# End of attention in a five-stage macaron block: two chunks routed beside it, the last sums and the last projection moved

## The chip, the cores and the metric

The kernel runs on one core of one Trainium2 chip. The metric is the device time of one execution in microseconds; smaller is better. The core's engines each work through their own instruction queue in order and wait for one another by semaphores: TensorE (PE) for matrix products and transposes into PSUM, VectorE (DVE), ScalarE (ACT), GpSimd (POOL), and SyncE (SP), which issues most DMAs.

## The reference

`x` has 2048 tokens (2 batches of 1024) of width 128, float32. Six residual steps follow one another, each on a layer norm of x:

```
x = x + 0.5 * L0_ffn(ln(x))     # 8 experts, top 2, gelu, hidden 256, 2 shared
x = x + L0_attn(ln(x))          # a decaying mix over time
x = x + 0.5 * L0_ffn(ln(x))
x = x + 0.5 * L1_ffn(ln(x))     # 16 experts, silu, hidden 64, shared 256
x = x + L1_attn(ln(x))          # softmax attention, 8 heads of 32
x = x + 0.5 * L1_ffn(ln(x))
```

What bears on the change is the last attention and the last feed-forward stage. The router of `L1_ffn`:

```
scores = sigmoid(x @ gate_weight.T)               # 16 experts in 4 groups
group_scores = (two best of each group).sum(-1)   # 2 best groups are kept
topk_idx = top 4 of scores in the kept groups
w = scores[topk_idx] / (sum + 1e-20) * 2.5
```

The attention: `softmax(q k^T / sqrt(32)) v` for every head, the heads joined, then `@ Wo.T`, added to x.

## The kernel before, in words

The stages have names in the code: F0a, A0, F0b, F1a, A1 (the softmax attention), F1b. x stays in SBUF. A feed-forward stage works on four chunks of 512 tokens; chunks 0 and 1 are the first batch, 2 and 3 the second.

**A feed-forward chunk** (`main`, one function of that name per engine). An FFN1 chunk has ten units: two shared ones and eight of two experts each. A unit is an up projection on PE (`up`, three matmuls, since float32 factors are split in a high and a low part), silu on ScalarE, a multiplication by the gate on VectorE (`gated`; PE spreads the gate over partitions, `gate`), the split of the result on ScalarE and GpSimd, and a down projection on PE (`down`, three matmuls into bank 5 of PSUM). `down` lags four units behind `up`; in the last four steps the first units of the next chunk start. `finish` transposes the result, and VectorE adds it to x.

**Routing a chunk** is a chain of named steps over the engines, hung beside the units of the chunk before: `stats` (VectorE: mean and variance), `rs` (GpSimd: power -0.5), `norm` (VectorE), `tr` (PE: transpose), `xh` and `xl` (ScalarE and VectorE: split), `router` (PE: three matmuls), `lg` (ScalarE: copy), `lt` (PE: transpose back), `sg` (ScalarE: silu, from which the sigmoid is had by a division), `rank`, `order`, `pair`, `comb`, `parts` (VectorE: small operations on 64 columns that end in the gates, `csplit`), `ct` (PE: transpose) and `ce` (ScalarE: copy). Dictionaries say beside which unit each step stands (`GATES1`, `READ1`, `BESIDE_LAST`). For the first chunk of a stage the small intermediate arrays of routing lie in SBUF, for the others in the PSUM bank R_BANK (`in_sbuf`, `routing`).

**The attention A1** has 64 units (`UNITS`) in eight phases of eight; a phase is 512 queries of four heads, a unit 128 keys of them. PE computes four score tiles (L1090) and ScalarE their exponentials (L1408, into one of two buffers in turn); PE weights the values of the unit before (L1102, bank 4). GpSimd adds the exponentials of two units, a pair (`add_pair`, L730), and PE sums the result over the keys with a matrix of ones (`prob_sums`, L1112, bank 5) in the next odd unit. ScalarE may write unit n+2's exponentials over unit n's only when GpSimd has read them. While a phase runs, PE and VectorE compute the maxima of the next one (L1053, L1871), in five of its units five tiles each; at its end the negated maxima go as rows by DMA into the operand of the next phase's scores. Phase 7, units 56 to 63, has no next one. `invert` (the reciprocal of the last phase's sums, in six parts) and `divide` stand on VectorE beside the phase that follows.

**At the end of A1** before the change: in units 52 to 63 the steps of `BESIDE_LAST` route F1b's chunk 0 whole and read chunk 1 (up to `lg`). Its `ct0` stands on PE behind unit 61, and everything behind it in PE's queue waits with it. GpSimd sums the last pair like the others (L730), PE adds it up, ScalarE copies sums and values out, VectorE inverts 512 columns in one instruction (`invert(PHASES - 1, 0, 1)`, L1892) and divides. PE meanwhile runs F1b's first four up projections (`first_units`), then `proj_out(1)` (L1138: the output projection of the second batch, 32 passes), waits until VectorE has added it to x (L1932), and only then enters F1b's chunks, the first two in a hardware loop. Chunk 1's gates are routed beside chunk 0.

The queues: PE, VectorE and ScalarE keep the order in which the code calls the steps; there is no planner in this part. SP only waits for each finished chunk and stores it.

## Time and profile before

| | us |
|---|---|
| median of 3 runs | 851.49 (850.89 to 852.92) |
| profiled execution, its own time | 846.65 |
| its span, first to last instruction | 844.9 |
| busy: PE, VectorE, GpSimd, ScalarE | 739.8, 579.3, 528.0, 521.1 |
| mean granted clock of PE | 0.943 |

The profiled execution is 4.8 us shorter than the median of the runs. In rows, "idle before" in square brackets is the time that the engine stood still ahead of an instruction, and the arrow names what ended it. PE's granted clock is 1.00 at 2.4 GHz and 0.50 at 1.2 GHz; a value between is a mean. The attention A1 ends at about 754 us.

### The profile page before, as it was taken

What the parts mean: (1) busy time and instruction counts of PE and PEld (TensorE: products, weight loads), DVE (VectorE), ACT (ScalarE), POOL (GpSimd) and SP (SyncE); (2) the same over time, 40 slices, a digit from 0 to 9 for tenths busy, and PEclk for the clock granted to TensorE, in tenths of its full rate; (3) what the DMA queues carried; (4) which work ended last, traced back from release to release, by engine and by line L of the source; (5) the groups of instructions that cost most, each with busy time, mean ns of one, the idle gap of its engine ahead of it and who ended that gap; (6) DMA issues with size and microseconds to landing.
All of it is one profiled execution on the core that took longest, in us unless ns stands there. A gap on an engine that the chain in (4) does not pass through costs nothing.

```text
span 844.9 us, 11565 instructions
## 1 busy us (share of the span) xinstructions
PE 739.8 (88%) x3404; PEld 462.5 (55%) x3439; DVE 579.3 (69%) x1519; ACT 521.1 (62%) x911; POOL 528.0 (62%) x461
## 2 busy tenths in 40 slices
PE   3899998753799999989987699999998999778897
PEld 2677776532577776666665344444444443236665
DVE  5647358799865465577678777786876878746763
ACT  3887886421587887866652266566564565754665
POOL 5789797511498886866672064565664666745666
PEclk9899999865799999999996599999999999989999
DMA  9100030000000000000006610070070030000000
GB/s 238 35 0 0 1 124 1 1 0 0 1 1 0 0 1 1 0 2 0 1 0 138 138 26 2 2 150 2 0 151 2 2 126 2 1 1 1 12 13 25
DMA packets 20089, 25.34 MB, mean 30 GB/s; under 512 B 5788, under 2 KB 14408, under 8 KB 19784
## 3 DMA queue, kind: packets, MB, share of 16 engines
q1 hardware_dynamic: 18744, 24.60, 11.5%
q8 instruction: 24, 0.39, 0.2%
q10 hardware_dynamic: 1264, 0.14, 0.1%
q14 instruction: 25, 0.20, 0.1%
q0 software_dynamic: 32, 0.00, 0.0%
HBM read 8.35 MB, written 3.67 MB: 14 GB/s over the span
## 4 chain that ended last, share of the span: by engine, by line
PE 56%; DVE 26%; ACT 6%; issue 5%; POOL 3%; DMA 1%; ACTq 0%; SPq 0%; DVEq 0%; POOLq 0%; another core or an unknown queue 0%
PE ps L1090 7%; PE ps L1102 6%; PE ps L1053 6%; PE ps L747 6%; PE ps L748 5%; PE ps L749 5%; PE ps L836 4%; PE ps L839 4%; PE ps L837 4%; PE ps L1112 3%; DVE mc L1871 3%; DVE hb L1691 3%; DVE mc L1866 2%; DVE xn L1527 2%; PE ps L828 1%
## 5 line engine op out<-in xcount | busy, mean ns | idle before, releaser
L664 POOL TENSOR_TENSOR qst<-hb,qst 128x512 fp32r<-128x512 f32 x144 | 187.3, 1305 | 64.0 <-ACT qst L1244 61.4
L1408 ACT ACTIVATE hb<-ps 128x512 f32<-128x512 f32 x256 | 142.1, 598 | 89.9 <-PE ps L1090 73.0
L1244 ACT ACTIVATE qst<-hb 128x512 fp32r<-128x512 f32 x240 | 151.1, 630 | 60.5 <-DVE hb L1691 59.6
L1691 DVE TENSOR_TENSOR hb<-hb,ps 128x512 f32<-128x512 f32 x192 | 130.1, 685 | 74.5 <-ACT hb L1235 35.1
L1871 DVE TENSOR_REDUCE mc<-ps 128x1 f32<-128x512 f32 x224 | 139.8, 677 | 42.4 <-PE ps L1053 42.3
L664 POOL TENSOR_TENSOR kst<-hb,qst 128x512 fp32r<-128x512 f32 x96 | 124.6, 1307 | 45.9 <-ACT qst L1244 45.3
L730 POOL TENSOR_TENSOR acc<-hb 128x512 f32<-128x512 f32 x65 | 82.6, 1288 | 95.4 <-ACT hb L1408 95.4
L1235 ACT ACTIVATE hb<-ps,b1T 128x512 f32<-128x512 f32 x160 | 109.8, 687 | 22.9 <-PE ps L749 22.3
L1090 PE MATMUL ps<-qst,kst 98*128 98x512 f32 x256 | 111.1, 448 | 6.3 <-DMA qst<-mt 3.5
L1090 PEld LDWEIGHTS ps<-qst,kst 98*128 98x128 f32 x256 | 48.2, 192 | 89.3 <-ACT hb L1408 58.0
L837 PE MATMUL ps<-qst,kst 128*128 128x512 f32 x240 | 95.2, 397 | 0.0
L1053 PE MATMUL ps<-kst,qst 96*128 96x512 f32 x224 | 88.0, 421 | 0.6 <-DVE mc L1871 0.3
L747 PE MATMUL ps<-xh,qk 128*128 128x512 f32 (+1 forms) x160 | 78.6, 491 | 4.2 <-issue 3.7
L730 POOL TENSOR_TENSOR hb<-hb 128x512 f32<-128x512 f32 x42 | 53.5, 1292 | 39.5 <-ACT hb L1408 39.5
L1102 PE MATMUL ps<-hb,v_sb 128*32 128x512 f32 x512 | 68.9, 611 | 0.0
L836 PE MATMUL ps<-qst,kst 128*128 128x512 f32 x160 | 64.6, 404 | 1.3 <-DVE hb L1691 1.2
L748 PE MATMUL ps<-xh,qk 128*128 128x512 f32 (+1 forms) x160 | 63.9, 399 | 0.0
L749 PE MATMUL ps<-xl,qk 128*128 128x512 f32 (+1 forms) x160 | 63.7, 398 | 0.0
L1235 ACT ACTIVATE hb<-ps 128x512 f32<-128x512 f32 x80 | 47.4, 594 | 20.7 <-PE ps L749 20.5
L1697 DVE SCALAR_TENSOR_TENSOR x<-ps,x 128x512 f32 (+1 forms) x16 | 11.1, 691 | 62.6 <-PE ps L850 62.6
L1053 PEld LDWEIGHTS ps<-kst,qst 96*128 96x128 f32 x224 | 43.1, 192 | 19.1 <-DVE mc L1871 13.3
L837 PEld LDWEIGHTS ps<-qst,kst 128*128 128x128 f32 x240 | 46.2, 193 | 10.1
(297 smaller groups left out, 1392.4 us busy)
## 6 DMA issues: line engine op xcount, KB each, us to landing
qst<-qk SPq DMA_DIRECT2D x48, 128.0 KB, 2.4
kst<-qk SPq DMA_DIRECT2D x48, 128.0 KB, 2.4
ffn_split<-qst SPq DMA_DIRECT2D x1, 1920.0 KB, 6.0
qst<-ffn_split SPq DMA_DIRECT2D x1, 1920.0 KB, 8.0
x<-in_L_attn_x_dram SPq DMA_DIRECT2D x2, 512.0 KB, 6.4
hb<-in_L_ffn_w_dram SPq DMA_DIRECT2D x1, 1024.0 KB, 7.7
out_dram<-x SPq DMA_DIRECT2D x4, 256.0 KB, 2.3
ffn_split<-kst SPq DMA_DIRECT2D x1, 640.0 KB, 9.1
```

Of the source, the lines that this page charges most:

```text
L664: nc.gpsimd.tensor_tensor(hidden_lo[u % SLOTS], hslot(S, u, True), hidden_hi[u % SLOTS].bitcast(F32), ALU.subtract).then_inc(hid_lo, 1)
L730: nc.gpsimd.tensor_tensor(pair_sum(pair, j), first[:, j, :], second[:, j, :], ALU.add).then_inc(A1.sm, 1)
L747: mm(out_ap, hi, rh, start=start, stop=False)
L837: mm(ps[:, Y_BANK, :], lo[:, c], hidden_hi[u % SLOTS], start=False, stop=False)
L1053: mm(ps[:, BANK_OF["half", p, i], :], qst[g][0:KROWS, qc, j, k * P:(k + 1) * P], kst[g][0:KROWS, j, half * CH:(half + 1) * CH], start=True ...
L1090: mm(ps[:, at % SC_BANKS, :], kst[g][0:ROWS, j, kt * P:(kt + 1) * P], qst[g][0:ROWS, qc, j, :], start=True, stop=True).then_inc(A1.sc, 1)
L1102: last = mm(ps[HD * j:HD * j + HD, 4, :], vv[:, b * KT + kt, c:c + HD], probs_of(at)[:, j, :], start=(kt == 0), stop=(kt == KT - 1))
L1235: A(hslot(S, u, u < f.NS), ps[:, U_BANKS[u % 3], :], f.act, bias=b1T[:, c:c + 1] if f.gelu else 0.0).then_inc(S.actd, 1)
L1244: A(hidden_hi[u % SLOTS], hslot(S, u, True), ACT.Copy).then_inc(hid_hi, 1)
L1408: A(probs_of(G * UN + n)[:, j, :], ps[:, at % SC_BANKS, :], ACT.Exp, scale=HD ** -0.5).then_inc(A1.ex, 1)
L1691: V.tensor_tensor(hslot(S, u, True), hslot(S, u, False), ps[:, G_BANKS[f.gate(u) % 2], :], ALU.mult).then_inc(S.gated, 1)
L1871: V.reduce_max(mc[:, k, i % 2:i % 2 + 1], ps[:, BANK_OF["half", p, i], :], AX.X).then_inc(A1.mxr, 1)
```

## The change

Eight edits belong together:

- `in_sbuf` holds only for gelu stages, so all FFN1 chunks keep the routing's intermediates in PSUM.
- For F1b's chunks 0 and 1, `sg` is an exponential of the negated logit, and the sigmoid is 1 / (1 + e).
- Both chunks are routed beside the attention. The statistics stand in units 46 and 47, the rest from unit 54 to 63; only `ct1` and `ce1` stand later. Keys of the new `BESIDE_LAST` count from unit 48. `BANK_LAST` gives the transposes, routers and normalisations PSUM banks (7, 6 and 3) that the maxima leave.
- GpSimd's `pow` for both stands behind pair 23 instead of pairs 26 and 28.
- GpSimd leaves out the last pair; `last_pair` on PE multiplies the exponentials of both units by ones directly.
- ScalarE no longer copies the last sums; VectorE takes the reciprocal from PSUM.
- The output projection of the second batch is cut in two halves (`out_last`), beside units 5 and 7 of F1b's chunk 0; the additions follow in units 6 and 8, and the reading of chunk 2 (`stats2` to `lg2`) from unit 7 on. PE waits for the reciprocal (`A1.inv`) before it enters the chunk.
- F1b's four chunks are written out one after the other, without a loop.

The core of the diff (the other hunks pass `S` or a bank through the helpers, and make the same calls on each engine):

```diff
+        def in_sbuf(S, n):
+            return S.ffn.gelu and isinstance(n, int) and n == 0
...
-        BESIDE_LAST = {4: ("stats0",), 7: ("norm0",), 8: ("tr0", "xh0", "xl0"), 9: ("router0", "lg0", "stats1"),
-                       10: ("lt0", "sg0"), 11: ("rank0", "order0", "norm1"), 12: ("pair0",),
-                       13: ("comb0", "parts0", "ct0", "ce0"), 14: ("tr1", "xh1", "xl1"), 15: ("router1", "lg1")}
+        BESIDE_LAST = {-2: ("stats0",), -1: ("stats1",), 6: ("norm0",), 7: ("norm1", "tr0", "xh0", "xl0"),
+                       8: ("router0", "lg0", "tr1", "xh1", "xl1"), 9: ("lt0", "sg0", "rank0"), 10: ("order0", "pair0"),
+                       11: ("comb0", "parts0", "router1", "lg1"), 12: ("ct0", "ce0", "lt1", "sg1"), 13: ("rank1",),
+                       14: ("order1", "pair1"), 15: ("comb1", "parts1")}
+        BANK_LAST = {("tr", 0): R_BANK, ("tr", 1): 3, ("router", 0): T_BANK, ("router", 1): 3, ("norm", 0): R_BANK,
+                     ("norm", 1): T_BANK}
+        BEHIND_LAST = {4: ("ct1", "ce1"), 5: ("out0",), 6: ("add0",), 7: ("out1", "stats2"), 8: ("rs2", "add1"),
+                       10: ("norm2",), 12: ("tr2", "xh2", "xl2"), 13: ("router2", "lg2")}
...
+                    if S is F1B and places is GATES1 and at and at[1] == 1:
+                        continue
...
+        def following(n):
+            return tuple((F1B, n + k) if n + k < NCH else None for k in (1, 2))
...
-            for pair in range(PAIRS):
+            for pair in range(PAIRS - 1):
                 add_pair(pair)
-                if pair == PAIRS - 6:
-                    pow_ln(F1B, 0)
-                if pair == PAIRS - 4:
-                    pow_ln(F1B, 1)
-            ffn(F1B)
+                if pair == PAIRS - 9:
+                    pow_ln(F1B, 0, 0)
+                    pow_ln(F1B, 1, 1)
+            main(F1B, 0, (F1B, 1), None, lambda u: run_named(BEHIND_LAST.get(u, ()), {"rs": pow_ln}, F1B))
+            for n in range(1, NCH):
+                main(F1B, n, *following(n))
...
+            def out_last(S, h):
+                pe.wait_ge(A1.ao, 2 * NG * NB)
+                if h:
+                    pe.wait_ge(A1.xu, QC + h)
                 ao = seq[:, 0:2 * T].rearrange("p (g t) -> p g t", g=NG)
-                for t in range(KT):
+                for t in range(TT):
+                    c = slice((h * TT + t) * P, (h * TT + t + 1) * P)
                     for g in range(NG):
-                        last = mm(ps[:, 6 + t // TT, (t % TT) * P:(t % TT + 1) * P], ao[:, g, t * P:(t + 1) * P],
-                                  a1o[:, g, :], start=(g == 0), stop=(g == NG - 1))
+                        last = mm(ps[:, R_BANK, t * P:(t + 1) * P], ao[:, g, c], a1o[:, g, :], start=(g == 0), stop=(g == NG - 1))
                 last.then_inc(A1.pj, 1)
-                pe.wait_ge(A1.xu, 2 * b + 2)
+            def last_pair():
+                for j in range(HG):
+                    mm(ps[HD * j:HD * j + HD, 5, :], ones[:, :], probs_of(UNITS - 2)[:, j, :], start=False, stop=False)
+                weighted_sums(UNITS - 1)
+                for j in range(HG):
+                    last = mm(ps[HD * j:HD * j + HD, 5, :], ones[:, :], probs_of(UNITS - 1)[:, j, :], start=False, stop=True)
+                last.then_inc(A1.pv, 1)
...
-            weighted_sums(2 * PAIRS - 1)
-            prob_sums(PAIRS - 1)
+            last_pair()
             pe.wait_ge(f1_kept, 64)
             first_units(F1B)
-            proj_out(1)
-            ffn(F1B)
+            pe.wait_ge(A1.inv, PHASES)
+            main(F1B, 0, (F1B, 1), None, lambda u: run_named(BEHIND_LAST.get(u, ()), {**STEPS_PE, "out": out_last}, F1B))
+            for n in range(1, NCH):
+                main(F1B, n, *following(n))
...
+                    if scores_by_exp(S, n):
+                        A(silu_of_logits(), rlog(16), ACT.Exp, scale=-1.0).then_inc(S.d2, 1)
+                    else:
+                        A(silu_of_logits(), rlog(16), ACT.Silu, bias=nudge[:, 0:1]).then_inc(S.d2, 1)
...
-            sums_out(NB * NG * QC - 1)
...
+                if scores_by_exp(S, n):
+                    ch(V.tensor_scalar(v3, silu_of_logits(), 1.0, MOST, ALU.add, ALU.min))
+                    ch(V.reciprocal(lg[:, :], lg[:, :]))
+                else:
+                    ch(V.tensor_scalar(v3, rlog(16), NUDGE, None, ALU.add))
+                    ch(V.reciprocal(lg[:, :], lg[:, :]))
+                    ch(V.tensor_tensor(v3, v3, silu_of_logits(), ALU.mult))
+                ch(V.tensor_copy(routing(S, n, "lg"), lg[:, :]))
...
-            invert(PHASES - 1, 0, 1)
-            divide(PHASES - 1)
+            dve.wait_ge(A1.pv, PAIRS)
+            V.reciprocal(rec, ps[:, 5, :]).then_inc(A1.inv, 1)
             gated(F1B, 0, 2)
             gated(F1B, 0, 3)
-            for h in range(2):
-                add_out(1, h, 6 + h)
-            ffn(F1B)
+            dve.wait_ge(A1.ocv, PHASES)
+            divide(PHASES - 1)
+            def normalise_behind(S, n):
+                dve.wait_ge(A1.xu, NB * QC)
+                normalise_beside(S, n, S.chain)
+            steps = {**steps_of(F1B), "add": lambda S, h: add_out(1, h, R_BANK), "norm": normalise_behind}
+            main(F1B, 0, (F1B, 1), None, lambda u: run_named(BEHIND_LAST.get(u, ()), steps, F1B))
+            for n in range(1, NCH):
+                main(F1B, n, *following(n))
```

## Rows read from the trace of the kernel before

**Rows 1.** Page: busy us by engine; two groups: count, busy us, mean ns.

```profile
PE 739.8 (88%) x3404; PEld 462.5 (55%) x3439; DVE 579.3 (69%) x1519; ACT 521.1 (62%) x911; POOL 528.0 (62%) x461
...
L1408 ACT ACTIVATE hb<-ps 128x512 f32<-128x512 f32 x256 | 142.1, 598 | 89.9 <-PE ps L1090 73.0
...
L1691 DVE TENSOR_TENSOR hb<-hb,ps 128x512 f32<-128x512 f32 x192 | 130.1, 685 | 74.5 <-ACT hb L1235 35.1
```

**Rows 2.** Windows: stretch, length, busy us of PE, PEld, DVE, ACT, POOL; granted clock.

```profile
684.00:696.00 12.00, 12.00 (x67) 5.03 (x65) 10.24 (x18) 7.80 (x15) 7.38 (x7) 1.00 0.56 215
...
714.34:754.04 39.70, 30.46 (x170) 10.62 (x167) 21.40 (x61) 24.42 (x44) 24.62 (x20) 0.91 0.00 1
...
754.04:765.15 11.11, 7.40 (x49) 5.95 (x47) 7.23 (x6) 5.61 (x9) 4.22 (x3) 1.00 0.00 0
...
765.15:786.70 21.55, 19.26 (x85) 13.27 (x88) 14.03 (x62) 13.08 (x25) 12.53 (x10) 1.00 0.00 1
...
726.00:737.00 11.00, 8.76 (x50) 2.41 (x42) 9.46 (x34) 8.71 (x15) 6.75 (x6) 1.00 0.00 1
...
737.00:742.00 5.00, 0.56 (x5) 0.56 (x6) 4.71 (x11) 0.00 (x0) 3.33 (x3) 0.67 0.00 0
...
742.00:746.00 4.00, 4.00 (x16) 1.40 (x16) 0.00 (x0) 2.61 (x5) 0.00 (x0) 0.56 0.02 4
```

**Rows 3.** TensorE's timeline, 728 to 766: start, us, line, operands, count, idle before.

```profile
728.97 0.51 PE L1090 MATMUL ps<-qst,kst 98*128 98x512 f32 x1 [1.74 <-ACT hb L1408]
...
741.44 0.61 PE L799 MATMUL ps<-identb,csplit 128*128 128x128 bf16 x4 [4.66 <-DVE csplit L1574]
...
753.04 0.62 PE L1112 MATMUL ps<-hb,ones 128*32 128x512 f32 x2 [1.67 <-POOL acc L730]
...
759.64 3.84 PE L1138 MATMUL ps<-a1o,seq 128*128 128x128 f32 x32 [1.71 <-DVE seq L1901]
...
765.15 0.50 PE L747 MATMUL ps<-xh,qst 128*128 x1 [1.67 <-DVE x L1932]
```

**Rows 4.** ScalarE's timeline behind the Silu, 727 to 731.

```profile
727.02 1.28 ACT L1408 ACT_TABLE_LOAD   x1
...
728.32 2.07 ACT L1408 ACTIVATE hb<-ps 128x512 f32<-128x512 f32 x4
```

**Rows 5.** GpSimd's timeline, 719 to 740: the pair sums.

```profile
719.72 2.53 POOL L730 TENSOR_TENSOR hb<-hb 128x512 f32<-128x512 f32 x2 [2.23 <-ACT hb L1408]
...
729.00 1.28 POOL L730 TENSOR_TENSOR acc<-hb 128x512 f32<-128x512 f32 x1 [3.30 <-ACT hb L1408]
...
735.25 3.85 POOL L730 TENSOR_TENSOR acc<-hb 128x512 f32<-128x512 f32 x3 [1.26 <-ACT hb L1408]
```

**Rows 6.** Line 1545 on VectorE: count, shortest, median, longest ns, by home.

```profile
L1545 DVE TENSOR_TENSOR ps<-gsum,ps x6: 222/223/223, 366.2 to 815.1; 128x64 f32<-128x64 f32 x6
...
L1545 DVE TENSOR_TENSOR cmp<-gsum x2: 210/776/1343, 330.0 to 729.0; 128x64 bf16<-128x64 f32 x2
```

**Rows 7.** VectorE's timeline, units 48, 52 and from 754 to 780.

```profile
683.46 1.89 DVE L1871 TENSOR_REDUCE mc<-ps 128x1 f32<-128x512 f32 x3 [2.14 <-PE ps L1053]
...
703.05 0.86 DVE L1505 BATCH_NORM_STATS2 stats<-x 128x6 f32<-128x128 f32 x4
...
704.37 0.43 DVE L1512 TENSOR_TENSOR mv<-mv,plus_eps 128x8 f32<-128x8 f32 x1
...
754.81 3.35 DVE L1892 RECIPROCAL seq<-seq 128x512 f32<-128x512 f32 x1 [5.41 <-ACT seq L1422]
...
769.80 0.21 DVE L1600 TENSOR_SCALAR lg<-ps 128x64 f32<-128x64 f32 x1
...
779.12 0.22 DVE L1574 TENSOR_TENSOR csplit<-ps,csplit 128x64 bf16<-128x64 f32 x1
```

**Rows 8.** TensorE's timeline in F0b's last chunk.

```profile
339.23 0.50 PE L836 MATMUL ps<-qst,kst 128*128 128x512 f32 x1 [0.81 <-DVE hb L1691]
```

**Rows 9.** TensorE's timeline in unit 53.

```profile
705.45 0.50 PE L1053 MATMUL ps<-kst,qst 96*128 96x512 f32 x1 [0.33 <-DVE mc L1871]
```

More of the change, by code:

```diff
@@ L60 @@
 TAKEN = -3.2e38
-LOWEST = -3.4e38
+MOST = 3.0e38
 class Ffn:
@@ L354, in silu_of_logits, with scores_by_exp @@
             return ps[:, R_BANK, :].rearrange("p (t e) -> p t e", t=TT)[:, :, 32:48]
+        def scores_by_exp(S, n):
+            return S is F1B and n < 2
         def read_bank(S):
@@ L362, in router_bank, with routing @@
             return R_BANK if S.ffn.gelu else T_BANK
-        def in_sbuf(n):
-            return isinstance(n, int) and n == 0
-        def routing(n, name):
+        def in_sbuf(S, n):
+            return S.ffn.gelu and isinstance(n, int) and n == 0
+        def routing(S, n, name):
             sbuf, lo, width = {"lg": (lg, 64, 64), "r1": (r1, 192, 64), "best": (small, 272, 4), "gsum": (gsum, 272, 16),
@@ L372, in routing @@
                                }[name]
-            if not in_sbuf(n):
+            if not in_sbuf(S, n):
                 return ps[:, R_BANK, lo:lo + width]
@@ L772, in tr_in, with router @@
                 last.then_inc(S.tt, 1)
-            def router(S, n):
+            def router(S, n, bank=None):
                 pe.wait_ge(S.xl, n + 1)
                 f = S.ffn
-                if not f.gelu:
+                if bank is not None:
+                    pass
+                elif not f.gelu:
                     if not isinstance(n, int) or n:
@@ L1298, in main @@
                 beside_unit(S, N + 2, STEPS_ACT, nxt, far)
+                if beside:
+                    beside(N + 2)
                 beside_unit(S, N + 3, STEPS_ACT, nxt, far)
+                if beside:
+                    beside(N + 3)
                 take(S, n)
@@ L1597, in rank @@
                 s4 = lg[:, :].rearrange("p (g k) -> p g k", k=4)
-                p4 = routing(n, "lg").rearrange("p (g k) -> p g k", k=4)
+                p4 = routing(S, n, "lg").rearrange("p (g k) -> p g k", k=4)
                 v3 = lg[:, :].rearrange("p (t e) -> p t e", t=TT)
-                ch(V.tensor_scalar(v3, rlog(16), NUDGE, None, ALU.add))
-                ch(V.reciprocal(lg[:, :], lg[:, :]))
-                ch(V.tensor_tensor(v3, v3, silu_of_logits(), ALU.mult))
-                if not in_sbuf(n):
-                    ch(V.tensor_copy(routing(n, "lg"), lg[:, :]))
+                if scores_by_exp(S, n):
[6 more added lines that the diff above has]
+                ch(V.tensor_copy(routing(S, n, "lg"), lg[:, :]))
                 V.tensor_tensor(pairs[:, :, 0:3], s4[:, :, 0:3], p4[:, :, 1:4], ALU.add)
@@ L1609, in rank @@
                 ch(V.reduce_max(gsum[:, :], pairs[:, :, :], AX.X))
-                if not in_sbuf(n):
-                    ch(V.tensor_copy(routing(n, "gsum"), gsum[:, :]))
-                compare(ch, n, gsum[:, :], routing(n, "gsum"), TT, 4)
+                ch(V.tensor_copy(routing(S, n, "gsum"), gsum[:, :]))
+                compare(S, n, gsum[:, :], routing(S, n, "gsum"), TT, 4)
             def order(S, n):
@@ L1662, in comb @@
                     return
-                ch(V.scalar_tensor_tensor(r, ranks[:, :], 0.0, routing(n, "lg"), ALU.is_lt, ALU.mult))
+                ch(V.scalar_tensor_tensor(r, ranks[:, :], 0.0, routing(S, n, "lg"), ALU.is_lt, ALU.mult))
                 v3 = r.rearrange("p (t e) -> p t e", t=TT)
-                ch(V.reduce_sum(routing(n, "sum"), v3, AX.X))
-                ch(V.tensor_scalar(routing(n, "sum_eps"), routing(n, "sum"), 1e-20, None, ALU.add))
-                ch(V.reciprocal(small[:, 4, :], routing(n, "sum_eps")))
+                ch(V.reduce_sum(routing(S, n, "sum"), v3, AX.X))
+                ch(V.tensor_scalar(routing(S, n, "sum_eps"), routing(S, n, "sum"), 1e-20, None, ALU.add))
+                ch(V.reciprocal(small[:, 4, :], routing(S, n, "sum_eps")))
                 ch(V.scalar_tensor_tensor(v3, per_token(small[:, 4, :], 16), 2.5, v3, ALU.mult, ALU.mult))
             def parts(S, n):
-                split_gates(S, S.chain, routing(n, "r1")[:, 0:TT * S.ffn.E])
+                split_gates(S, S.chain, routing(S, n, "r1")[:, 0:TT * S.ffn.E])
             STEPS_DVE = {"stats": lambda S, n, slot=0: stats_of(S, n, S.chain, slot),
```

70 lines of the change are left out of this document (39 added, 31 removed).

## The prediction

> **What bounds the kernel now.** I read the page first [rows 1]: TensorE (PE) is busy 88% of the span, so a microsecond comes out only where PE idles or runs at its low clock level. The table of windows [rows 2] shows such a place. From 714.34 (first scores of unit 56) to 754.04 (first up projection of stage F1B) PE is busy 30.46 of 39.70 us; to 765.15 (first `main` chunk of F1B) 7.40 of 11.11; the chunk behind that, to 786.70, 19.26 of 21.55. PE's own timeline then names each wait [rows 3]: 1.74 us for ScalarE's exponentials, 4.66 for `csplit` (`ct0` transposes what `parts0` wrote), 1.67 for GpSimd's last pair sum, 1.71 for the last division, 1.67 for the output's addition to x. Behind the 4.66 us the granted clock is 0.67 and then 0.56, that is, mostly the 1.2 GHz level, where 737 to 742 had held 0.56 us of PE work [rows 2].
>
> The other engines' timelines say what ended these waits. ScalarE: two table loads around the one Silu `sg0`, of which one stands in [rows 4], 1.28 us each. GpSimd: two sums take 2.53 us, the four of a pair 5.06, and the next pair starts at 729.00 instead of soon after 719.72 + 5.06 = 724.8, because its input stood behind the loads [rows 5]. VectorE: `rank0` reads and writes SBUF, where a 64-element compare took 0.21 us in one case and 1.34 in the other, beside GpSimd's additions; the same line with a home in PSUM took 0.22 in all six [rows 6]; the last reciprocal of 512 columns takes 3.35 us in a row [rows 7].
>
> **The change, part by part.** All times below are on the scale of the profiled execution (span 844.9, own time 846.65, so 1.75 us lie around it). The median of the runs shown is 851.49, 4.8 us above; I take the saving from that median as it is.
>
> *Homes in PSUM for F1A's first chunk.* `in_sbuf` is now false for every FFN1 chunk, so F1A's chunk 0, routed in F0B's last chunk, changes too. Added: two small copies, about 0.2 us each. Removed: SBUF forms that are slow beside GpSimd; four instructions of 0.87 to 1.06 us stand in that stretch, against 0.22 with a PSUM home [rows 6]. PE waited 0.81 us there for a multiply queued behind them [rows 8]. I take a saving of 0.8; bounds 0 (the next wait takes its place) and 1.2 (half as much again, from smaller waits).
>
> *Statistics moved to units 46 and 47.* `stats` took VectorE from 703.05 to 704.80, 1.75 us; two are 3.5 us. At the end of unit 47 VectorE idles 2.14 us before the first maxima of unit 48 [rows 7], so some 1.35 us stick out. PE's fourth maximum of the unit waits for the read of the first, the scores stand behind it in PE's queue, and PE has no slack in this phase (12.00 us busy of 12.00 [rows 2]): -1.25 (0 to -2, if the small add at the end meets GpSimd, as the one of 0.43 did [rows 7]). The old place gives back PE's 0.33 us [rows 9]. The two `pow` on GpSimd move between pairs 23 and 24, where it has slack. Taken: -0.9 net; bounds +0.3 and -1.7.
>
> *Phase 7 (units 56 to 63).* `scores_by_exp` stays in the table of the exponentials: both loads (2.56 us) and the restart of the pair behind them go. `norm0`, `norm1`, `tr0` move in front of unit 56, beside the DMA of the maxima's rows; `xh0` and `xl0` follow at once, and `router0`, `tr1` in unit 56 find their inputs there. Routing chunk 0 on VectorE: chunk 1's went from 769.80 to 779.34, 9.5 us, with six multiplies of the running chunk between [rows 7]; so `rank0` to `parts0` take some 9 us with the inversion steps, and now start about two units earlier. My count: pair 28 starts near 720.1 (`xh1` delays its first exponential by some 0.4), `lt0` ends at 722.3, `sg0` at 722.8, `rank0` (2.4 us of the 9.5) at 725.2, an inversion step and `order0`, `pair0` at 728.2, another and `comb0`, `parts0` at 731.1. PE has three units behind `lt0`, some 2.1 us each (scores and weighted values), the sums of a pair 1.0, `router1` 0.7 and about 0.8 of waiting: 722.3 + 8.8 = 731.1. So PE reaches `ct0` as its input ends: the 4.66 us go, and with them the low clock (4.00 us busy at 0.56 [rows 2] are 1.76 us too many). This is the tightest place; see the rivals. Chunk 1's routing ends some 3 us before PE needs it at `ct1`. GpSimd does not sum pair 31 (5.1 us off its queue); PE adds both units itself: eight more matmul passes, 1.0 us, the price of those from 753.04 to 754.04 [rows 2, 3], against the wait of 1.67. Also on PE: `lt1`, four passes at the output projection's 3.84 / 32 = 0.12 us [rows 3], 0.5. So PE's work is 30.46 - 1.76 + 1.0 + 0.5 = 30.2. Waits left: exponentials (62,3) and (60,3) behind the sums of the pair before (each pair needs 5.06 on GpSimd plus two exponentials, about 6.3, under PE's 7.5 per pair with routing), `xh1` and `lg1` ahead of exponentials on ScalarE: I take 1.9 us. The stretch becomes 32.1, a saving of 7.6. Bounds: 9.5 with no wait, 2 if `ct0` stays as late as it was.
>
> A rule speaks against homes in PSUM. A PSUM form took 0.22 us on VectorE, the fast SBUF one 0.21 [rows 6]: a loss of 0.01 per instruction. The Trainium skill, "VectorE: DVE Perf Modes", section "The TRN2 errata — SBUF-src ops pay a fixed extra latency per instruction", gives a PSUM source 120 fixed cycles against 58, 0.065 us more. Over some 12 instructions that would be an estimated 0.8 us on the way to `ct0`, and the time 839.1 instead of 838.3. The rows decide.
>
> *From the first up projections to `main`.* Before: 11.11 us [rows 2], namely copy, table load, 3.35 us reciprocal and division in a row, 3.84 us of output projection, addition. After: `last_pair` releases the reciprocal, which reads bank 5 directly; its 3.35 us run beside ScalarE's load (1.28) and PE's up projections (7.40 us of work less the 3.84, 3.56). PE waits for `inv`, since `down` writes bank 5: 3.35 + 0.25 = 3.6 us. Saving 7.5; a reciprocal of this size that reads PSUM isn't in the trace, and the SBUF row is the nearest, so I keep 3.35; bounds 6.5 (1 us dearer) and 7.6 (PE's own work). What is late next would be this reciprocal; if `wv` or ScalarE's copy slipped, up projection 3 would wait instead, some tenths.
>
> *F1B's chunk 0.* PE's 19.26 us lose `lt1` (0.5) and gain both output halves, 3.84 [rows 3]. The waits of 2.3 us there (`ct1` and `tr2` behind VectorE's routing of chunk 1) go with that routing; new ones come: `out1` for `add0`, nothing; `tr2` to `router2` with only one `down` between, since chunk 2's reading moved to the end of the chunk: ScalarE's copy 0.60, VectorE's operation on a whole bank 0.69 (the means of such forms [rows 1]) and hops against 0.7 of work, 0.8 us; `norm2` behind GpSimd's `pow`, 0.2. So 22.6 + 1.0 = 23.6 against 21.55: -2.05; bounds -1.05 (no wait) and -4.35 (the old waits stay too).
>
> *Straight code instead of the loop.* The start of the loop shows in the 1.67 us before 765.15 [rows 3], counted already; a step between chunks is worth 0.2. SP's queue (outputs) is passed by nothing.
>
> *Sum.* 0.8 - 0.9 + 7.6 + 7.5 - 2.05 + 0.2 = 13.15 us. Profiled execution 833.5; against the median 851.49 - 13.15 = **838.3**. Cross-check: from 714.34 to 786.70 PE is busy 57.1 of 72.4 us; 57.1 - 1.76 + 1.0 = 56.4 plus waits of 3.0 (1.9, 0.1, 1.0) is 59.4, 13.0 saved before the two small terms.
>
> A second weighing: the loads. Each stands at 1.28 us, and the exponentials behind the second begin 0.02 after its end [rows 4], so 2.6 us. The Trainium skill, "ScalarE: Activation LUTs", section "What ACT_TABLE_LOAD costs", adds a drain of 1.38 to each switch, 5.3 for two; by it the time would be an estimated 835.6. The rows show no such drain here.
>
> **Rivals.**
> *Routing late.* `ct0` in unit 60 still waits for `parts0`: two chunks' steps in VectorE's strict order, some left with two SBUF operands (1.34 us instead of 0.22). For: VectorE took 14.4 us from the end of the Silu, at 727.0, to `ct0`'s start in the trace [rows 3, 4], and my margin is tenths. Against: the normalisation and the slow forms that lay between are gone. Price: 4.66 + 1.76 stay, less 1 of pace: gain 13.15 - 5.5 = 7.7, time 843.8.
>
> *The pair cycle holds.* The pace is set by sums and exponentials: pairs 28 to 29 took 9.28 us before [rows 5]. If ScalarE's inserted copies keep 8 instead of 7.5 per pair and the last pair must wait too, 3 us are lost: 841.3. For: the sums are in the chain. Against: 6.25 us between the starts at 729.00 and 735.25 [rows 5], where nothing was inserted.
>
> *Slower: the low clock.* If PE, with its many short waits from unit 56 on, is granted 1.2 GHz, work costs double: the 22.6 us of chunk 0 alone would give 838.3 + 22.6 = 860.9; the change turns slower once more than 13.15 + 1.7 = 14.9 us of PE work run low. Against: from 726 to 737 PE was busy 8.76 of 11 us at granted 1.00, and only the stretch with 0.56 of 5 lowered it [rows 2].
>
> *It does not do what it says.* The work only moves: the projections in chunk 0 and chunk 2's late reading cost what the end gains, 851. For: -2.05 is among the least sure terms. Against: PE's idle time is counted, not argued, and PE's work grows by 1.0 us only.
>
> **How the numbers follow.** Forecast 838.3 (836 to 841 by the bounds): 0.66. Pair cycle: 0.13. Routing late: 0.12. More gain than forecast (no waits, 834 to 836): 0.03. No change: 0.03. Slower: 0.03. A measurement of this kernel tells 0.2%, 1.7 us, from no change. Faster 0.94, same 0.03, slower 0.03. The range takes in both late rivals and the free case: 834.0 to 844.5.
>
> **What would show it.** In the profile of after: no table load between the exponentials; `ct0` without a wait over 1 us; PE's clock at 1.00 from 714 to the end of chunk 0; first up projection near 746, `main` near 750, chunk 1's start near 774; PE waiting on VectorE's maxima for about 1.25 us at unit 48; no gap before the multiply in F0B's last chunk; output projections of 1.9 us each in chunk 0, and a wait before `router2`. Wrong: a wait over 3 us at `ct0`, at `inv`, or in chunk 0, or a granted clock under 0.9 there.

## The result, and the profile after

The kernel after takes 830.83 us (median of 5 executions, 829.22 to 832.95) against 851.71 (850.89 to 853.5) for the kernel before: ratio 0.976, 95% interval 0.9738 to 0.9781. That is 20.9 us saved where 13.15 were forecast, and the time lies below the range of 834.0 to 844.5. A second set of executions gave 829.3 (827.94 to 833.72), ratio 0.9767 (0.9723 to 0.9811).

The profiled execution of after has its own time 829.22 and its span 827.2. The span fell by 17.7 us, the own times (846.65 to 829.22) by 17.43. The other 3.45 us of the 20.88 are not in these two profiles: before's profiled execution lay 5.06 below its median, after's only 1.61 below. Each kernel's executions come in a short form and in one some 4 us longer, in which the low clock falls elsewhere (last experiments below), and the profile of before shows the short one.

The 17.7 us by stages, each from one landmark of TensorE (PE) to the next, in the two profiles:

| stretch | before | after | saved | forecast |
|---|---|---|---|---|
| F0B's last chunk (routing homes of F1A chunk 0) | 34.36 | 32.23 | 2.13 | 0.8 |
| units 48 to 55 (statistics moved in) | 31.68 | 32.18 | -0.50 | -0.9 |
| phase 7, from the last weighted sums before unit 56 to the first up projection | 40.70 | 31.35 | 9.35 | 7.6 |
| first up projection to `main` | 11.11 | 3.55 | 7.56 | 7.5 |
| F1B's chunk 0 | 21.55 | 22.78 | -1.23 | -2.05 |
| F1B's chunks 1 to 3 | 58.20 | 57.64 | 0.56 | 0.2 |
| sum | | | 17.87 | 13.15 |

The first lines of the page of after answer to [rows 1], busy us of PE by share of the span and instructions:

```profile
PE 735.0 (89%) x3447; PEld 462.3 (56%) x3447; DVE 568.7 (69%) x1523; ACT 518.2 (63%) x908; POOL 522.3 (63%) x457
```

PE is busy 4.8 us less although eight passes of sums are additional. The table of windows of after, for the stretches of [rows 2] and F0B's last chunk (length, busy us of PE, PEld, DVE, ACT, POOL, granted clock):

```profile
711.88:743.23 31.35, 29.94 (x188) 10.93 (x187) 19.43 (x91) 23.05 (x46) 18.78 (x15) 1.00 0.01 1
743.23:746.78 3.55, 3.53 (x19) 2.30 (x15) 3.42 (x2) 3.54 (x6) 0.65 (x1) 1.00 0.00 0
746.78:769.56 22.78, 22.03 (x115) 16.57 (x116) 11.26 (x28) 13.87 (x27) 15.94 (x13) 1.00 0.00 1
324.30:356.53 32.23, 32.23 (x147) 24.35 (x147) 21.00 (x73) 26.76 (x46) 26.71 (x22) 1.00 0.00 1
```

The first and the last of these stretches as they were before:

```profile
713.34:754.04 40.70, 31.46 (x175) 10.78 (x175) 22.40 (x63) 25.42 (x46) 25.23 (x20) 0.92 0.01 1
324.36:358.72 34.36, 33.16 (x144) 24.02 (x147) 23.53 (x71) 26.59 (x46) 26.77 (x22) 1.00 0.00 0
```

PE is busy 29.94 of 31.35 us in phase 7, at a granted clock of 1.00 (2.4 GHz) from end to end; before, it was busy 31.46 of 40.70 at a mean of 0.92. F0B's last chunk has no idle time left. The timeline of TensorE in after, to be held against [rows 3, 9] (start, us, line, operands, count, idle before and its releaser):

```profile
683.31 0.50 PE L1073 MATMUL ps<-kst,qst 96*128 96x512 f32 x1 [0.92 <-DVE mc L1922]
...
729.39 0.50 PE L1110 MATMUL ps<-qst,kst 98*128 98x512 f32 x1 [0.47 <-ACT hb L1451]
...
730.83 0.40 PE L819 MATMUL ps<-identb,csplit 128*128 128x128 bf16 x4
...
742.25 1.04 PE L1174 MATMUL ps<-hb,ones 128*32 128x512 f32 x8
743.23 0.50 PE L764 MATMUL ps<-xh,qst 128*128 128x512 f32 x1
...
746.78 0.51 PE L764 MATMUL ps<-xh,qst 128*128 128x512 f32 x1
...
750.43 1.95 PE L1165 MATMUL ps<-a1o,seq 128*128 128x128 f32 x16
...
767.00 0.50 PE L764 MATMUL ps<-xh,rt 128*128 128x512 f32 x1 [0.51 <-DVE xl L1507]
```

The waits of 1.74, 4.66, 1.67, 1.71 and 1.67 us are gone. In phase 7 four of 0.23 to 0.47 are left, all for ScalarE; the transposes of `csplit` (L819) start without one. New are 0.92 at unit 48 and 0.51 ahead of the router in chunk 0.

VectorE's timeline in after, against [rows 7]:

```profile
681.43 1.23 DVE L1558 TENSOR_TENSOR mv<-mv,plus_eps 128x8 f32<-128x8 f32 x1
682.58 1.87 DVE L1922 TENSOR_REDUCE mc<-ps 128x1 f32<-128x512 f32 x3
...
729.78 0.22 DVE L1622 TENSOR_TENSOR csplit<-ps,csplit 128x64 bf16<-128x64 f32 x1
...
743.36 3.36 DVE L2002 RECIPROCAL seq<-ps 128x512 f32<-128x512 f32 x1 [2.35 <-PE ps L1174]
```

The maxima of unit 48 start behind the statistics, whose small addition took 1.23 us here. `csplit` is complete at 730.00, 0.8 us before PE comes to it. The reciprocal out of PSUM takes 3.36 us, as the one out of SBUF took 3.35 [rows 7], and starts with the last sum.

GpSimd's pair sums, against [rows 5]: the starts of pairs 28, 29 and 30 are 6.26 and 6.90 us apart, where 28 to 29 had taken 9.28.

```profile
719.53 2.53 POOL L746 TENSOR_TENSOR hb<-hb 128x512 f32<-128x512 f32 x2 [2.73 <-ACT hb L1451]
...
725.79 1.30 POOL L746 TENSOR_TENSOR acc<-hb 128x512 f32<-128x512 f32 x1 [1.25 <-ACT hb L1451]
...
732.69 3.77 POOL L746 TENSOR_TENSOR acc<-hb 128x512 f32<-128x512 f32 x3 [1.88 <-ACT hb L1451]
```

The comparison line in after, all with a PSUM home, against [rows 6]: shortest, median and longest ns are one value.

```profile
L1592 DVE TENSOR_TENSOR ps<-gsum,ps x8: 222/223/223, 329.7 to 797.5; 128x64 f32<-128x64 f32 x8
```

### The profile page after: what moved, and what is told of

Read it like the earlier page. It is cut to its first block, busy times and chain, and to the rows that moved or that the text cites. A ratio compares the mean times of both kernels' runs of the same rounds, so it can differ in the third digit from the quotient of the medians.

```text
span 827.2 us, 11386 instructions
## 1 busy us (share of the span) xinstructions
PE 735.0 (89%) x3447; PEld 462.3 (56%) x3447; DVE 568.7 (69%) x1523; ACT 518.2 (63%) x908; POOL 522.3 (63%) x457
## 4 chain that ended last, share of the span: by engine, by line
PE 63%; DVE 23%; ACT 6%; issue 3%; POOL 2%; DMA 2%; SPq 1%; ACTq 0%; DVEq 0%; POOLq 0%
PE ps L1110 8%; PE ps L1122 7%; PE ps L1073 6%; PE ps L764 6%; PE ps L765 5%; PE ps L766 5%; PE ps L859 5%; PE ps L856 5%; PE ps L857 5%; PE ps L1132 3%; DVE hb L1742 3%; DVE mc L1922 3%; PE ps L848 2%; DVE mc L1917 2%; DVE v_sb L1833 2%
## 5 line engine op out<-in xcount | busy, mean ns | idle before, releaser
L746 POOL TENSOR_TENSOR acc<-hb 128x512 f32<-128x512 f32 x63 | 80.1, 1290 | 94.4 <-ACT hb L1451 94.4
L746 POOL TENSOR_TENSOR hb<-hb 128x512 f32<-128x512 f32 x40 | 50.5, 1279 | 32.8 <-ACT hb L1451 32.8
L1748 DVE SCALAR_TENSOR_TENSOR x<-ps,x 128x512 f32<-128x512 f32 (+1 forms) x16 | 11.1, 692 | 60.6 <-PE ps L870 60.6
```

The costliest lines, as they stand in the source:

```text
L746: nc.gpsimd.tensor_tensor(pair_sum(pair, j), first[:, j, :], second[:, j, :], ALU.add).then_inc(A1.sm, 1)
```

## The experiments

### The homes in PSUM: put back in after, put alone into before

In after, F1A's chunk 0 back in SBUF (the first lines of the edit; its two copies go with it):

```diff
-            return S.ffn.gelu and isinstance(n, int) and n == 0
+            return (S.ffn.gelu or S is F1A) and isinstance(n, int) and n == 0
```

> The kernel after with F1A chunk 0's routing homes back in SBUF, all else as after. Theory: the homes alone made F0B's last chunk 2.1 us shorter (34.36 to 32.23), more than the 0.8 predicted, because a stall of TensorE costs more than the idle time that the trace shows; so that chunk comes back to 34.4, VectorE's comparisons there to about 0.78 and 1.34 us, and the time is after's plus 2.1, about 832.9. Rival: the homes are worth their 0.8 to 1.2 us and the rest came from code that stands elsewhere in the program; the chunk comes to 33.0 to 33.5, the time to 831.6 to 832.

In before, the homes of that chunk moved to PSUM and nothing else:

```diff
-            return isinstance(n, int) and n == 0
+            return (S.ffn.gelu or S is F1B) and isinstance(n, int) and n == 0
```

> The kernel before with the routing homes of F1A's chunk 0 in PSUM and nothing else of the change. Putting them back into SBUF in the kernel after made F0B's last chunk 34.34 us from 32.23. Theory: the homes alone are worth these 2.1 us, so here the chunk falls from 34.36 to 32.2 and the time by 2.1, the rest as before. Rival: a part of the 2.1 comes only together with the other order of statistics and the straight code of after; the chunk then stays above 33.

Put back: 834.95 us (834.32 to 836.78), F0B's last chunk 34.34. Put alone into before: that chunk 32.24, time 847.88 (845.8 to 854.6), ratio 0.9978 (0.9946 to 1.0011).

```profile
324.31:356.55 32.24, 32.23 (x147) 24.36 (x147) 21.00 (x73) 26.76 (x46) 26.74 (x22) 1.00 0.00 1
```

So the homes alone are worth 2.1 us in their stage, in either surrounding, and the rival falls. For the time of the whole program put alone into before, the interval includes no change at all. Its profiled execution, 846.97, is no shorter than the first one of before (846.65): the 2.1 us stand in its trace, but between 803 and 823 us it loses 1.6 of them again, where its granted clock falls (0.79 from 800 to 808). TensorE's timeline of that chunk with the homes back in SBUF:

```profile
334.22 0.50 PE L856 MATMUL ps<-qst,kst 128*128 128x512 f32 x1 [0.39 <-DVE hb L1744]
...
338.31 0.50 PE L856 MATMUL ps<-qst,kst 128*128 128x512 f32 x1 [0.80 <-DVE hb L1744]
```

The idle column shows 0.39 + 0.80 = 1.19 us, yet 2.1 are lost. Where the rest is can be read from the starts. In before the first of the two waits stood like this:

```profile
334.34 0.40 PE L749 MATMUL ps<-xl,qk 128*128 128x512 f32 x1
335.13 0.50 PE L836 MATMUL ps<-qst,kst 128*128 128x512 f32 x1 [0.40 <-DVE hb L1691]
335.46 0.39 PE L837 MATMUL ps<-qst,kst 128*128 128x512 f32 x1
335.69 0.40 PE L839 MATMUL ps<-qst,kst 128*128 128x512 f32 x1
```

Matmuls in a row start 0.23 us apart, but each is drawn 0.40 long. From 334.34 to 335.13 there are 0.79, so 0.56 were lost and 0.40 shown as idle; behind the wait the next start comes after 0.33 instead of 0.23. Matching the matmuls of before to those with the homes in PSUM one by one, the first wait costs 0.65 us in all, the second (0.81 of idle) 1.10, and two steps of 0.1 to 0.2 with no idle shown follow near 343 and 345: together 2.1. Each of these two waits thus costs 0.25 to 0.29 us more than its idle figure.

The other surprise is in the times: with the homes put back the median is 4 to 6 us above after's two, not 2.1, and alone in before the median beside them is 3.5 higher, which its interval does not tell from nothing. The last experiments of this section take that up.

### ScalarE's table loads back

```diff
-            return S is F1B and n < 2
+            return False
```

> The kernel after with the gate value of F1B's chunks 0 and 1 by Silu, so that ScalarE loads tables between the exponentials of attention's last units again: four loads of about 1.28 us. Theory: after's phase 7 came out at 31.35 us where 33.1 was predicted since ScalarE keeps ahead of TensorE there (its four waits are 1.28 us in all); with two loads per chunk, 2.56 us each, ScalarE falls behind twice, TensorE waits about 2 us at each of the two places, and phase 7 takes 34.5 to 36. Rival: the slack of four score buffers hides the loads, phase 7 stays within 1 us of 31.35, and the gain there came from the clock and from the taken-out table loads only as far as they let it stay up.

834.26 us (833.96 to 837.22). From unit 55's last rows to the first up projection it takes 38.02 us, 4.6 more than after's 33.44; behind that, to the end of chunk 0, nothing differs. ScalarE's timeline around the first Silu and TensorE's waits:

```profile
720.66 0.60 ACT L1451 ACTIVATE hb<-ps 128x512 f32<-128x512 f32 x1
721.29 1.28 ACT L1262 ACT_TABLE_LOAD   x1
722.58 0.29 ACT L1262 ACTIVATE ps<-ps,nudge 128x64 f32<-128x64 f32 x1
722.89 1.28 ACT L1451 ACT_TABLE_LOAD   x1
724.18 2.07 ACT L1451 ACTIVATE hb<-ps 128x512 f32<-128x512 f32 x4
```

```profile
724.83 0.50 PE L1110 MATMUL ps<-qst,kst 98*128 98x512 f32 x1 [2.66 <-ACT hb L1451]
...
737.74 0.51 PE L1110 MATMUL ps<-qst,kst 98*128 98x512 f32 x1 [1.87 <-ACT hb L1451]
```

PE waits 2.66 and 1.87 us: one wait for each pair of loads, nearly the full 2.56 us each time. The theory holds, the four score buffers hide none of it, and the clock stayed at 1.00 all the same (709 to 746). So the table loads alone are worth about 4.6 us with two chunks routed there.

### The last pair's sums back on GpSimd

```diff
-            for pair in range(PAIRS - 1):
+            for pair in range(PAIRS):
...
-            last_pair()
+            weighted_sums(UNITS - 1)
+            prob_sums(PAIRS - 1)
```

> The kernel after with the last pair of exponentials summed by GpSimd again in place of by TensorE alone (the two weighted sums stay). Theory: of the 7.56 us that the way from the first up projection to chunk 0's main part lost (11.11 to 3.55), GpSimd's addition (2.1 to 2.3 us beside VectorE) is what stands between the last exponential and the probabilities' sum; with it back, TensorE waits about 1.5 to 2.5 us ahead of the last sum, so the time is 832.3 to 833.3. Rival: the last weighted sums and the additions of VectorE cover it, and nothing changes within 0.5 us.

834.36 us (831.5 to 836.43). In its trace the stretch from unit 55 to the end of chunk 0 takes 62.26 us, after's 59.36. TensorE's wait, and the window behind it:

```profile
747.89 0.82 PE L1132 MATMUL ps<-hb,ones 128*32 128x512 f32 x2 [2.22 <-POOL acc L746]
```

```profile
748.00:754.00 6.00, 6.00 (x23) 3.36 (x23) 3.56 (x2) 2.44 (x5) 0.65 (x1) 0.72 0.00 0
```

The wait is 2.22 us, at the upper end of what was expected, and the eight passes that PE saves do not pay for it. Not expected was the second line: behind the wait the granted clock is 0.72 over 6 us in which PE is fully busy, so 1.7 us of low clock (6.0 times 0.28) come on top in this execution. Two of its four took 836.4 us and two 831.5 and 832.3, and only one of the long ones is profiled, so its median says little. In before, the clock had fallen in this stage behind the wait of 4.66 us [rows 2].

### The last output projection back ahead of chunk 0

```diff
-        BEHIND_LAST = {4: ("ct1", "ce1"), 5: ("out0",), 6: ("add0",), 7: ("out1", "stats2"), 8: ("rs2", "add1"),
+        BEHIND_LAST = {4: ("ct1", "ce1"), 7: ("stats2",), 8: ("rs2",),
...
+            for h in range(2):
+                out_last(F1B, h)
+            pe.wait_ge(A1.xu, NB * QC)
...
+            for h in range(2):
+                add_out(1, h, 6 + h)
```

> The kernel after with both halves of the last output projection and their additions ahead of chunk 0 again, as the kernel before had them. Theory: the first up projection to chunk 0's main part takes 7 to 8.5 us again in place of 3.55 (two halves of 1.95 and 2.02 us, behind the divide that ends some 2.4 us after the last sum, and the additions), chunk 0 gets back its 1.2 to 2 us (22.78 to 20.8 to 21.5), and the sum is after's time plus 2.5 to 4. Rival: chunk 0 does not get back what it lost, since its wait of 0.51 ahead of the router matmuls of chunk 2 and not the two halves is what lengthens it; then it is plus 4.5 to 5.5.

833.65 us (832.29 to 838.19). First up projection to `main` 10.70 us (after 3.55), from there to the finish of chunk 0 18.59 (after 22.37):

```profile
754.86 3.81 PE L1163 MATMUL ps<-a1o,seq 128*128 128x128 f32 x32 [2.58 <-DVE seq L1953]
759.45 0.50 PE L764 MATMUL ps<-xh,qst 128*128 128x512 f32 x1 [0.78 <-DVE x L1987]
```

So the sum was expected well (3.4 us by these two stretches, 2.5 to 4), its parts were not: the projection is not cheaper inside chunk 0, chunk 0 pays 3.78 us for passes that take 3.81 ahead of it. What is gained is the waits around it, 2.58 and 0.78. Of the forecast's 7.5 us for the first stretch, then, 3.8 are work that only moved.

### The statistics later: a kernel that beats both

```diff
-        BESIDE_LAST = {-2: ("stats0",), -1: ("stats1",), 6: ("norm0",), ...
+        BESIDE_LAST = {-1: ("stats0",), 4: ("stats1",), 6: ("norm0",), ...
-7: ("out1", "stats2"), 8: ("rs2", "add1"), 10: ("norm2",), 12: ("tr2", "xh2", "xl2"),
+7: ("out1", "stats2", "rs2"), 8: ("add1",), 9: ("norm2",), 11: ("tr2", "xh2", "xl2"),
```

GpSimd's `pow` of chunk 1 moves with it, behind pair 26.

> The kernel after with the statistics of F1B's chunks 0 and 1 later (chunk 0's in unit 47, chunk 1's in unit 52) and those of chunk 2, its normalization and transposition one step earlier inside chunk 0. After has two waits that these set: 0.92 us ahead of unit 48, where VectorE's maxima start late behind the statistics, and 0.51 us ahead of chunk 2's router matmuls in chunk 0. Theory: TensorE feels only these waits, so units 46 to 55 fall by 0.5 to 0.9 us, chunk 0 by 0.4 to 0.6, and the time by 0.9 to 1.4 in all. Rival: the statistics cost VectorE the same wherever they stand, beside GpSimd's sums, so the wait moves to the unit that has them now, and only chunk 0's 0.5 us is gained or nothing at all.

826.91 us (825.66 to 827.79 in 6 executions), ratio to before 0.9723 (0.9684 to 0.9762); after, measured beside it, 829.3. Units 48 to 55 take 31.69 us (after 32.18, before 31.68) and no wait is left at unit 48; from `main` to chunk 0's finish it takes 21.48 (after 22.37), with no wait ahead of the router. The theory's sum holds at its upper end, 1.4 us in these two stretches, and its split does not: 0.49 where 0.5 to 0.9 were expected, and 0.89 for a wait of 0.51 where 0.4 to 0.6 were. A part of the rival is true as well: behind the statistics of chunk 1 a wait of 0.33 us is back, as before had it [rows 9]:

```profile
701.61 0.50 PE L1074 MATMUL ps<-kst,qst 96*128 96x512 f32 x1 [0.33 <-DVE mc L1923]
```

Part of the 2.4 us between the medians is that none of its six executions was a long one.

A further step did not help: chunk 3's normalization two steps earlier, in F1A and F1B alike.

```diff
-        READ1 = dict(stats=4, rs=4, norm=9, tr=11, xh=11, xl=11, router=13, lg=13)
+        READ1 = dict(stats=4, rs=4, norm=7, tr=11, xh=11, xl=11, router=13, lg=13)
```

> The kernel with the later statistics (826.9 in the run before) and, for F1A and F1B, the normalization of the chunk after next two units earlier, ahead of the routing's last steps on VectorE. In F1B's chunk 1 TensorE waits 1.52 us for that normalization ahead of the transposes of chunk 3. Theory: the transposes find their input, the split gates come 1.1 us later but TensorE reaches them with some slack, and F1B's chunk 1 falls by 0.5 to 1.5 us and F1A's chunks 0 and 1 by up to as much: 824 to 826.4. Rival: the gates then are what is late, the wait moves to their transposes, and the time stays within 0.5 us of 826.9.

832.49 us (829.73 to 832.77), by the medians 5.6 slower. F1A's chunks 0 and 1 went from 21.38 and 21.60 us to 22.06 and 22.27, F1B's chunk 1 from 20.85 to 21.46: the gates came late instead, as the rival has it. These 2.0 us are what the edit cost; of the 6.9 between the two profiles, 2.5 stand ahead of 30 us, where both run the same code, and 2.1 around the low clock at 440. In F1B's chunk 1 the wait of 1.52 us ahead of the transposes of chunk 3 is gone, and these two stand in TensorE's timeline:

```profile
787.07 0.40 PE L820 MATMUL ps<-identb,csplit 128*128 128x128 bf16 x4 [1.26 <-DVE csplit L1623]
...
789.82 0.39 PE L849 MATMUL ps<-cT,sel 128*128 128x512 bf16 x1 [0.53 <-ACT cT L1267]
```

The two waits add up to 1.79 us, 0.27 more than the one they replace, and the chunk grew by 0.61. The profile also has the low clock at 440 to 446, ahead of attention, but not at 646 to 652; the next paragraphs are about that.

### Why the medians moved 3.4 us more than the profiles: both kernels once more, and a delay without a wait

> The kernel before, unchanged, profiled once more. Theory: the profiled execution of before (846.65 us) was merely a fast one among its executions, so a second profiled execution lies nearer the median of 851.7, and the about 4 us that it is longer lie in stages that the change does not touch; the saving that the profiles show (17.7 us of span) is then the true one, and the rest of the 20.9 in the medians is spread between executions. Rival: the kernel before is always quicker when profiled, so this one comes out at 846 to 847 again, and the change saves some 3 us more in unprofiled executions than any trace shows. In both cases the stages that the change touches are to agree with the first profile within 0.5 us each (F0B's last chunk 34.4, unit 54 to the first up projection 40.7, from there to chunk 0's main part 11.1, chunk 0 21.6).

> The kernel after, unchanged, profiled once more. Theory: the kernel before, profiled again, was 4.1 us longer than in its first profile (850.74 against 846.65), 3.4 of that where the change is not (the stretch from F1A's last finish to unit 0's rows 37.45 against 35.59, unit 0 to 1 35.33 against 34.73, units 40 to 47 37.77 against 36.26, there at a granted clock of 0.95 against 1.00). Executions of either kernel fall on the short or the long form of these stretches by chance; so more executions of after give a median of 831 to 833 and the saving of the medians comes down from 20.9 to 18.5 to 20. Rival: after falls on the short form more often because of the change, its median stays at 830 to 831, and 20 to 21 us are saved. The stages of the change repeat within 0.3 us in both.

Before again: 850.88 us (848.63 to 852.49, 10 executions), profiled 850.74. Its stages of the change repeat those of the first profile; 4.7 us more lie in four places: F1A's last chunk 19.90 (19.16 before), from there to unit 0's rows 37.45 (35.59), to phase 1 35.33 (34.73), units 40 to 47 37.77 (36.26). After again: 829.3, profiled 827.94, four of its six executions at 827.9 to 830.2 and two at 833.4 and 833.7. So the rival stands, as far as these few executions tell: after falls on the short form more often. The windows that tell the forms apart, in before again, for the end of F1A and for unit 40 (PE busy is the second figure behind the stretch, the clock the third from the end):

```profile
438.00:444.00 6.00, 5.22 (x18) 4.14 (x19) 1.51 (x3) 2.92 (x6) 5.38 (x2) 0.72 0.00 0
646.00:652.00 6.00, 4.62 (x26) 3.66 (x26) 1.94 (x2) 0.70 (x2) 1.98 (x2) 0.72 0.02 4
```

and in after:

```profile
438.00:444.00 6.00, 6.00 (x26) 4.58 (x26) 4.59 (x8) 4.89 (x10) 5.66 (x2) 1.00 0.02 3
646.00:652.00 6.00, 6.00 (x39) 3.87 (x35) 2.31 (x4) 2.88 (x6) 2.55 (x2) 1.00 0.00 0
```

In the short form the clock falls at 428 to 436 instead (0.79, where PE is busy 6.75 of 8 us in after), and not at all in units 40 to 47. After lacks the waits in F0B's last chunk, and it comes to F1A 2.1 us sooner. To part the two, after was delayed by matmuls that wait for nothing:

```diff
-                for t in range(TT):
+                for t in range(5 * TT if S is F0B and isinstance(n, int) and n == NCH - 1 else TT):
+                    t = t % TT
```

> The kernel after, with the four transposes that end F0B's last chunk done five times over (16 more transposes, about 0.12 us apart, so some 1.9 us of busy TensorE); nothing else changes, and the routing homes stay in PSUM. Executions come in a short and a long form: of the kernels with F1A chunk 0's homes in SBUF 7 of 49 executions were short, of those with the homes in PSUM about 27 of 39; the long form is some 4 us longer (low clock at 438 to 444 and again at 646 to 652). Theory A: what decides is when F1A starts, counted from the start of the program; so with F1A 1.9 us later, and no wait of TensorE, most executions are long: median 834.5 to 836 (after's long executions, 833 to 833.7, plus 1.9). Theory B: what decides is TensorE's waiting in F0B's last chunk itself (0.40 and 0.81 us of idle time with the homes in SBUF); there is none here, so most executions are short: median 830.5 to 832.5.

The other kernel has `S is F0A` there.

> The same 16 transposes more, but at the end of F0A's last chunk, so that the whole second half of the program, F0B included, runs 1.9 us later. Theory A (the time at which F1A starts decides): most executions are long, median 834.5 to 836, as with the transposes at the end of F0B. Theory B (TensorE's waits in F0B's last chunk decide): mostly short, 830.5 to 832.5. If this one and the other disagree, it is the distance between F0B and what went before it, the mixing stage with its low clock from 172 to 220, that counts.

Late: 832.77 us (830.6 to 834.19). Early: 834.88 (834.41 to 835.6, 4 executions). The delay itself is 1.74 us (2.40 for the 20 transposes instead of 0.66). Without it the early ones would lie at 832.7 to 833.9, where after's long executions are; the late ones at 828.9 to 832.5, on both sides. In both traces the low clock is where before again had it:

```profile
438.00:444.00 6.00, 5.33 (x19) 4.41 (x20) 1.99 (x4) 3.32 (x7) 5.94 (x2) 0.72 0.00 0
646.00:652.00 6.00, 4.62 (x26) 3.66 (x26) 1.93 (x2) 0.71 (x2) 1.98 (x2) 0.72 0.02 4
```

(the windows of the kernel with the early delay). Theory B falls: no wait stands in F0B there, and the long form comes all the same. Theory A counts from the start of the program, and can be held against all thirteen profiles by the time at which F0B's last transposes start (with 1.74 us added for the late delay):

| low clock at | kernel and start, us |
|---|---|
| 428 to 436 (short) | best 354.5, after again 355.6, after 356.5, homes alone in before 356.5, loads back 356.6, before 358.7 |
| 438 to 444 (long) | last pair on GpSimd 356.2, normalization earlier 357.1, early delay 357.1, late delay 357.5, before again 357.7, homes back 357.8, projection ahead 357.8 |

Eleven of the thirteen agree with one limit between 356.6 and 357.1; the last pair on GpSimd and the first profile of before stand against it. This start is set by more than the change. F0A's last transposes, up to which all thirteen run the same code, start between 164.3 and 167.6 us, and at 166.3 and 165.4 in the two profiles of after; from there it is 190.2 us with the homes in PSUM, 192.3 with them in SBUF, and 191.9 with a delay. So executions can differ at F1A's start by more than the homes' 2.1 us, which could bring one program now into the one form and now into the other; no run isolates that, and two forms do not cover all, for executions of before lie between 845.8 and 856.4 us. Theory A is borne out in the main and isn't the whole. The homes and the delays point, in four to ten executions each, to the long form coming more often with 1.7 to 2.1 us more ahead of F1A; what decides in the single execution stays open.

## Why the prediction was wrong, step by step

**The base.** The prediction took "the saving from that median as it is", with a profiled execution 4.8 us below it. That step failed in substance: the distance was not a fixed cost of executions, it was one form against the other: before profiled again took 850.74, and after's profile lay 1.61 below its median. That the homes' 2.1 us changed the mix of forms fits the runs, and what decides between the forms is open. This step makes 3.4 of the 7.7 us that were missed; profile against profile, the forecast was 833.5 and the measured own time 829.22.

**Homes, 0.8 with bounds 0 and 1.2: 2.13.** The mechanism was right, the term was mis-sized, and its upper bound too. It priced one wait of 0.81 by its idle figure; there were two, each cost 0.25 to 0.29 us more than the figure, and two steps without any idle figure added 0.35.

**Statistics, -0.9: -0.50.** The wait at unit 48 is 0.92, where 1.25 was taken; the old wait of 0.33 [rows 9] is gone. The small addition did meet GpSimd (1.23 us), as the lower bound allowed for.

**Phase 7, 7.6: 9.35.** The chain was forecast closely: `csplit` complete at 731.1 and PE there at 731.1, measured 730.00 and 730.83; no table loads; clock 1.00. The term of the waits left was 1.9 us, measured 1.4 idle. The term that failed is PE's work: forecast 0.26 less than before, measured 1.52 less (31.46 to 29.94). The low clock had been undersized, as this line of before shows:

```profile
738.00:746.00 8.00, 4.56 (x19) 1.97 (x20) 3.74 (x9) 2.61 (x5) 2.33 (x2) 0.57 0.01 2
```

4.56 us of work at 0.57 are 2.0 us too many, not 1.76. The passes of the last pair took 0.86 and 0.98 us by eights, so the 16 of them for the eight of 1.0 are +0.8, not +1.0. And seven waits became four; an estimate, if each of the three carries the 0.27 us in the busy column that the two waits of F0B showed, is 0.8. Together 0.2 + 0.2 + 0.8 = 1.2 of the 1.26, but no run isolates these parts.

**First up projection to `main`, 7.5: 7.56.** Right, with the reason given: PE works 3.53 us beside a reciprocal of 3.36. The experiment adds that half of it is work moved into chunk 0.

**Chunk 0, -2.05: -1.23.** PE's work is 22.03 where 22.6 was counted: the two halves take 1.70 and 1.78 from start to the next start, not half of 3.84 each, which is 0.36 of the 0.57. The waits are 0.75 instead of 1.0: 0.51 ahead of the router, where 0.8 was forecast, and 0.24 ahead of the chunk's last transposes, which before had too. Of the old waits, read as `ct1` and `tr2` behind the routing, only `tr2`'s 1.49 was that; 0.43 stood ahead of a down projection, for a multiply.

**The loop, 0.2: 0.56.** The 0.2 rested on no row. From finish to finish, chunk 1 takes 20.85 us where it took 21.53, and chunks 2 and 3 are the same within 0.02. In chunk 1 two waits for VectorE fell (0.44 to 0.20, and one of 0.17 that is gone); no run parts the loop from the rest of the change, so what a step of the loop costs stays open.

The rivals that would have cost time (routing late, the pair cycle, the low clock) did not come; "more gain than forecast" had 0.03 and was what came. All five terms that missed did so on the same side; of the two largest misses, homes had taken the idle column as the price of a wait, and so, by the estimate above, had phase 7 in about half of its 1.75.

On the two rules: the comparison with a PSUM home (one of its two sources lies there) took 222 to 223 ns in all eight cases, 12 more than the fastest in SBUF [rows 6], the reciprocal out of PSUM 3.36 us against 3.35, and the chain from `sg0` to `csplit` 8.2 us where 8.3 were counted. The 62 cycles more that the Trainium skill, "VectorE: DVE Perf Modes", section "The TRN2 errata — SBUF-src ops pay a fixed extra latency per instruction", gives to a PSUM source did not show. Nor did a drain: in the run with the loads back, a load of 1.28 us began 0.03 after the last exponential, and the activation behind it 0.01 after its end. By the 1.38 us of the Trainium skill, "ScalarE: Activation LUTs", section "What ACT_TABLE_LOAD costs", the four loads would take ScalarE an estimated 10.6 us; the trace has 5.1 (four of 1.28), and the stretch grew by 4.6.

## What to carry to other kernels

Price a wait of TensorE from start to start of its matmuls, not by the idle column: for the two waits that could be matched here it is about 0.27 us more each, over half of the shorter one's figure of 0.40. Before taking a saving from a profile to a median, look at where the low clock lies in the profile and whether other executions have it there; a shift of 2 us upstream went with another place. And small statistics that come free of a wait in one unit can cost one in the next: look for the engine's own idle stretch, and place them there.

## What the runs showed that was not expected

Behind a wait of 2.22 us the granted clock was 0.72 over 6 us. The forecast had trusted that the clock holds through waits of this size, since it had held from 726 to 737 with 8.76 of 11 us busy [rows 2]. In the kernel with the table loads, waits of 2.66 and 1.87 us did not lower it from 709 to 746. And the same program shows its low stretches at two different places, 428 to 436 or 438 to 444 with another at 646 to 652, which makes some 4 us. Eleven of thirteen profiles sort by when F1A starts, and that start itself varies by 3.3 us in code that no kernel here changes. What decides between the two is open.
